# FiLM of three batches started during the last attention heads of a Perceiver layer, on one Trainium2 core

**Profile.** The page is one execution under the profiler, slowest core; times in us unless marked ns, Lnnn a source line. Parts: engine busy times, 40 slices in busy tenths (PEclk is TensorE's granted clock), DMA queues, the critical chain, the costliest instruction groups (busy, mean ns, idle before and its releaser), DMA issues.

```text
span 876.0 us, 9936 instructions
## 1 busy us (share of the span) xinstructions
PE 680.3 (78%) x3780; PEld 312.1 (36%) x3780; DVE 387.5 (44%) x1204; ACT 262.0 (30%) x556; POOL 222.3 (25%) x137
## 2 busy tenths in 40 slices
PE   5856449738351988984999999977835999999997
PEld 2322125314231533432444444444332333333333
DVE  4947988968972504775100252036353111111104
ACT  2928689478761110000221001137110111001110
POOL 2493976848788100000000010000021000000003
PEclk9976678868585898997899999989957999999999
DMA  9850322404434393000002305000564699999934
GB/s 289 300 210 1 95 73 77 164 1 159 153 117 105 109 399 112 0 1 0 0 1 72 120 1 192 1 0 1 193 243 166 261 372 365 386 376 370 366 110 143
DMA packets 63553, 133.67 MB, mean 153 GB/s; under 512 B 8016, under 2 KB 18192, under 8 KB 62992
## 3 DMA queue, kind: packets, MB, share of 16 engines
q1 hardware_dynamic: 59104, 123.65, 39.1%
q0 software_dynamic: 1920, 6.29, 2.5%
q10 hardware_dynamic: 2480, 3.08, 1.1%
HBM read 122.59 MB, written 8.32 MB: 149 GB/s over the span
## 4 chain that ended last, share of the span: by engine, by line
PE 63%; DVE 14%; ACT 9%; DMA 7%; POOL 4%; issue 3%; SPq 1%; DVEq 0%; ACTq 0%; POOLq 0%
PE PS L1322 7%; PE PS L1458 6%; PE PS L1328 6%; PE PS L1476 6%; PE PS L1289 5%; PE PS L1126 4%; PE PS L1159 4%; PE PS L1482 3%; PE PS L1345 3%; PE PS L1463 3%; DMA AR<-in_ctxT 3%; PE PS L1202 3%; DVE AR L883 2%; PE PS L1176 2%; DMA token_rows<-AR 2%
## 5 line engine op out<-in xcount | busy, mean ns | idle before, releaser
L394 POOL TENSOR_TENSOR RS<-VE,CST 128x1 f32<-128x1 f32 (+2 forms) x19 | 12.2, 644 | 342.7 <-DVE VE L805 336.2
L1176 PE MATMUL PS<-AR,QT 32*128 32x512 f32 x128 | 45.3, 792 | 48.3 <-ACT AR L558 47.8
L1159 PE MATMUL PS<-AR,WK 128*128 128x512 f32 x96 | 53.7, 715 | 22.5 <-DMA AR<-in_ctxT 22.5
L1095 DVE COPY AR<-PS 128x512 f32<-128x512 f32 x10 | 6.8, 691 | 138.3 <-PE PS L1126 138.3
L842 DVE MAX8 KA<-AR 128x8 f32<-128x64 f32 x512 | 66.4, 212 | 1.3 <-issue 1.0
L1289 PE MATMUL PS<-AR,TT 128*128 128x512 f32 x128 | 60.0, 625 | 2.2 <-ACT TT L698 2.2
L1322 PE MATMUL PS<-TT,AR 128*128 128x512 f32 x128 | 57.5, 612 | 0.7 <-issue 0.7
L536 ACT ACTIVATE TT<-PS 128x512 f32<-128x512 f32 x12 | 7.2, 597 | 169.9 <-PE PS L1126 169.9
L525 POOL DMA_INDIRECT AR<-expert_rows,SLU x8 | 8.3, 1037 | 194.4 <-DMA expert_rows<-TT 192.2
L1476 PE MATMUL PS<-AR,TT 128*32 128x512 f32 x512 | 56.4, 592 | 0.8 <-issue 0.8
L1126 PE MATMUL PS<-CST,AR 128*128 128x128 f32 x152 | 25.4, 306 | 40.8 <-DMA AR<-token_rows 18.9
(11 more groups left out here) (275 smaller groups left out, 1202.7 us busy)
## 6 DMA issues: line engine op xcount, KB each, us to landing
AR<-in_w SPq DMA_DIRECT2D x32, 2048.0 KB, 12.5
AR<-in_ctxT SPq DMA_DIRECT2D x16, 768.0 KB, 8.4
AR<-in_ctx SPq DMA_DIRECT2D x16, 768.0 KB, 7.5
AR<-in_W SPq DMA_DIRECT2D x2, 4096.0 KB, 20.5
token_rows<-AR SPq DMA_DIRECT2D x1, 2560.0 KB, 15.0
AR<-token_rows SPq DMA_DIRECT2D x5, 512.0 KB, 6.8
X<-in_x SPq DMA_DIRECT2D x2, 1024.0 KB, 5.5
AR<-AR POOLq DMA_DIRECT2D x8, 256.0 KB, 3.8
```

The lines of the kernel that those rows point to most:

```text
L1159: last = mm(PS[:, 4 + n % 2, :], WK[:, j, :], CXT[slot][:, j, :], start=j == 0, stop=j == KV - 1)
L1176: mm(PS[:, 2 * (k % 2) + j, :], QT[r, t], KT[b % 2][r, cols], start=True, stop=False)
```

**Timings so far.**

| | us |
|---|---|
| median of 3 runs (873.22 to 873.89) | 873.84 |
| the profiled execution, its own time | 877.79 |
| its span, first to last instruction | 876.0 |
| busy in the span: PE / DVE / ACT / POOL | 680.3 / 387.5 / 262.0 / 222.3 |
| mean granted TensorE clock (share of full) | 0.871 |

**Computes.**

```python
Q = (x_text @ Wq); K = (x_vision @ Wk)
scores = einsum(Q, K) / sqrt(32)
topv, topi = top_k(scores, 32); probs = softmax(topv)
attn_mean = scattered probs, mean over the 4 heads
c_t = attn_mean @ (x_vision @ Wv)
x = layernorm(x_text) * g_norm_in + b_norm_in
scale_in, shift_in = split(c_t @ W_film_in + b_film_in)
x = x * (1 + mod_gate * scale_in) + mod_gate * shift_in
y = s4d(x)                       # convolution by a kernel made of exp(dt*A), via DFT matrices
scale_out, shift_out = split(c_t @ W_film_out + b_film_out)
y = y * (1 + mod_gate * scale_out) + mod_gate * shift_out
xt = x_text + y
h = layernorm(xt) * g_ffn + b_ffn
xt = xt + gelu(h @ W1 + b1) @ W2 + b2
```

**Modification.**

`c_t` is made in two parts: for batches 0 to 2 (384 columns) as soon as their `CCT` is there, and for batch 3 (128 columns) later. FiLM-in and transform of batch 0 now stand on PE ahead of the fourth batch's `lags(3)`, `attended_rows(3)` and `context_rows(3)`; the fourth batch's context product and the spectrum follow, then FiLM-in of batch 1. The biases of both FiLMs come from two matmuls of one row each into the accumulating banks, the gate is folded in when ACT copies `c_t`, and DVE no longer handles them. The normalized text with its gain and bias is made by ACT (L706) and POOL (`gains`) ahead of time, the fourth quarter's `powers` moves from POOL to DVE (`last_powers`), the scale of FiLM-out is copied by ACT, gain and bias of the feed-forward layer norm move into ACT's copy of the transposed columns (`ffn_columns`), and `columns(b - 1)` moves behind the inverse of batch b. At the start, `exponentials(0)` moves forward on ACT, ctxT pieces 4 and 5 move forward on SP, and the statistics of the normalized text are taken early. Weights lie elsewhere in memory and are loaded earlier.

On ACT, in the first phases, before. `L566` to `L576` are `exponentials(0)`, `L546` copies keys, `L628` text columns, `L682` queries, and `L558` x8 with L615 after it are the scores of phase 2 and the first `powers`.

Eight activations stand ahead of `exponentials(7)`. The diff, cut to its core ("@@" and a word name the engine's function):

```diff
@@ sync queue
+            for n in (4, 5):
+                eng.wait_ge(S_["kt_ps"], n - 3)
+                load_ctxT(n)
             for n, a in ((2, "C_re"), (3, "C_im")):
...
-            for n in (4, 5):
-                eng.wait_ge(S_["kt_ps"], n - 3)
-                load_ctxT(n)
+            load(GFF[:, :], I["g_ffn"], "ld_small")
+            load(BFF[:, :], I["b_ffn"], "ld_small")
             eng.wait_ge(S_["zero"], 1)
...
-            eng.wait_ge(S_["s_ps"], GC * NPH)
-            load(WFI[:, :, :], I["W_film_in"].rearrange("(k p) n -> p k n", p=P), "ld_wfi")
+            eng.wait_ge(S_["s_ps"], GC * (NPH - 2))
+            for k in range(KD):
+                load(WFI[k], I["W_film_in"][k * P:(k + 1) * P, :], "ld_wfi")
...
+            eng.wait_ge(S_["s_ps"], GC * NPH)
+            load(WV[:, :, :], I["Wv"].rearrange("(k p) n -> p k n", p=P), "ld_wv")
...
+            eng.wait_ge(S_["masked"], NT - 2)
+            for k in range(2):
+                load(WFO[k], I["W_film_out"][k * P:(k + 1) * P, :], "ld_wfo")
+            eng.wait_ge(S_["masked"], NT)
...
-            eng.wait_ge(S_["g_ps"], 4)
             load(W1[:, :, :], I["W1"].rearrange("(k p) n -> p k n", p=P), "ld_w1")
...
+            eng.wait_ge(S_["x3"], B)
             load(W2[:, :, :], I["W2"].rearrange("(k p) n -> p k n", p=P), "ld_w2")
@@ gpsimd
+            def gains(b):
+
+                eng.wait_ge(S_["xn"], b + 1)
+                link(eng.tensor_tensor(XL[:, b, :], XL[:, b, :], G_IN, ALU.mult))
+                eng.tensor_tensor(XL[:, b, :], XL[:, b, :], B_IN, ALU.add).then_inc(S_["xlg"], 1)
...
-                if k == 0 and q:
+                if k == 0 and 1 <= q < 4:
                     powers(q - 1)
...
+                if i == NT - 1:
+                    eng.wait_ge(S_["ld_vin"], 32)
+                    gains(0)
+            for b in range(1, B):
+                gains(b)
@@ scalar
-            eng.wait_ge(S_["ld_small"], 16 * 5)
-            link(eng.activation(TM[:, :], TM8[:, :], ACT.Copy))
-            for m in range(NPH + 3):
+            eng.preload_act_table_set("natural_log_exp_and_others")
+            for m in range(NPH + 1):
                 q, late = divmod(m, 2)
-                if 1 <= m <= NPH:
+                if 2 <= m:
                     exponentials(m - 1)
...
+                    if q == 3:
+                        eng.wait_ge(S_["nb"], 1)
+                        eng.wait_ge(S_["masked"], NT - 3)
+                        for b in range(B):
+                            eng.activation(XL[:, b, :], XT[:, b, :], ACT.Identity, bias=NB2[:, b:b + 1],
+                                           scale=RS2[:, b:b + 1]).then_inc(S_["xn"], 1)
+                        eng.wait_ge(S_["ld_bf"], 64)
...
                         if m + 1 < NPH:
                             scores(m + 1, part)
+                        if m == 0 and part[0]:
+                            exponentials(0)
                         if q + 1 < B:
                             context_keys(q + 1, part)
...
+            eng.wait_ge(S_["ct_ps"], 1)
+            eng.wait_ge(S_["masked"], NT - 4)
+            for k in range(KD):
+                eng.activation(CTT[:, k, 0:3 * T], PS[:, k, 0:3 * T], ACT.Copy, scale=MG[:, 0:1])\
+                   .then_inc(S_["ct_sb"], 1)
+            attended_rows(3, range(4))
+            attended(3)
...
+            def ffn_columns(b):
+
+                eng.wait_ge(S_["th_ps"], b + 1)
+                for k in range(KD):
+                    last = eng.activation(TT[:, k, b * T:(b + 1) * T], PS[:, 5, k * P:(k + 1) * P], ACT.Identity,
+                                          bias=BFF[:, k:k + 1], scale=GFF[:, k:k + 1])
+                last.then_inc(S_["th_sb"], 1)
@@ vector
+            def modulate(b):
+
+                xl = XL[:, b, :]
+                eng.wait_ge(S_["xlg"], b + 1)
+                eng.wait_ge(S_["fi_ps"], b + 1)
+                link(tt(xl, PS[:, 0, :], xl, mul))
+                tt(xl, xl, PS[:, 1, :], add).then_inc(S_["x2"], 1)
+
+            def last_powers():
+
+                eng.wait_ge(S_["swap"], 32 * 4)
+                a1, a2 = (v[:, 3 * P:4 * P].unsqueeze(2).broadcast_to([P, P, LA]) for v in (A1, A2))
+                link(tt(PM, PM, a1, mul))
+                link(tt(PW, PW, a2, mul))
+                tt(PM, PM, PW, sub).then_inc(S_["powers"], 1)
+
+            modulate(0)
+            last_powers()
+            diagonal(3)
...
-                    normal(XT, b - 1, 3 + b, VEC["g_ffn"], VEC["b_ffn"], "xl")
+                    normal(XT, b - 1, 3 + b, done="xl")
...
-                link(film(U[1], PS[:, 6, :], BFO[:, 0, :]))
-                link(film(U[3], PS[:, 7, :], BFO[:, 1, :]))
+                eng.wait_ge(S_["s_out"], b + 1)
                 eng.wait_ge(S_["y_ps"], b + 1)
@@ tensor
-            for m in range(NPH + 3):
+            for m in range(NPH + 1):
...
+            def film(b, w, bank, row, sem):
+
+                for j in range(2):
+                    r = slice(row + 32 * j, row + 32 * j + 1)
+                    mm(PS[:, bank + j, :], c("ones")[r, :], BF[r, :], start=True, stop=False)
+                for j in range(2):
+                    for k in range(KD):
+                        last = mm(PS[:, bank + j, :], CTT[:, k, b * T:(b + 1) * T], w[k][:, j * D:(j + 1) * D],
+                                  start=False, stop=k == KD - 1)
+                last.then_inc(S_[sem], 1)
...
+            eng.wait_ge(S_["cct_sb"], 3)
...
+                    last = mm(PS[:, k, 0:3 * T], WV[:, j, k * P:(k + 1) * P], CCT[:, j, 0:3 * T],
+                              start=j == 0, stop=j == KV - 1)
...
+            film_in(0)
+            transform(0)
+            lags(3)
+            attended_rows(3, range(4))
+            context_rows(3)
+            attended(3)
...
+                    last = mm(PS[:, 0, k * T:(k + 1) * T], WV[:, j, k * P:(k + 1) * P], CCT[:, j, 3 * T:B * T],
+                              start=j == 0, stop=j == KV - 1)
...
+            film_in(1)
...
+            film_out(0)
+            inverse(0)
+            for b in range(1, B):
+                transform(b)
                 if b + 1 < B:
-                    film(b + 1, WFI, 4, "fi_ps")
...
+                    film_in(b + 1)
+                film_out(b)
+                inverse(b)
+                if b >= 2:
+                    eng.wait_ge(S_["th_sb"], b - 1)
+                columns(b - 1, 5, 0, "th_ps")
```

More of the change, by code:

```diff
@@ L671, in _ @@
                         powers(q)
+                    if q == 3:
[5 more added lines that the diff above has]
+                        eng.wait_ge(S_["ld_bf"], 64)
+                        for r in (0, 64):
+                            eng.activation(BF[r:r + 1, :], BF[r:r + 1, :], ACT.Identity,
+                                           bias=c("one")[r:r + 1, :], scale=MG[r:r + 1, 0:1]).then_inc(S_["bf"], 1)
+                        for r in (32, 96):
+                            eng.activation(BF[r:r + 1, :], BF[r:r + 1, :], ACT.Copy,
+                                           scale=MG[r:r + 1, 0:1]).then_inc(S_["bf"], 1)
                 else:
@@ L913, in _ @@
                                   ALU.subtract, ALU.mult).then_inc(S_["xt"], 1)
+            count[0] += 1
+            for b in range(B):
+                eng.wait_ge(S_["xt"], b + 1)
+                link(eng.bn_stats(out=BN[:, b, :], in_=XT[:, b, :]))
+            for b in range(B):
+                link(eng.bn_aggr(out=MV2[:, b, :], in_=BN[:, b, :]))
+            eng.tensor_scalar(VE2[:, :], MV2[:, :, 1], EPS, None, ALU.add).then_inc(S_["var"], 1)
             eng.wait_ge(S_["ld_a"], 16 * 4)
@@ L1214, in lags @@
                 eng.wait_ge(S_["powers"], q + 1)
+                eng.wait_ge(S_["steps"], q + 1)
                 if q:
@@ new lines, in film_in, with film_out, transform @@
+            def film_in(b):
+                if b:
+                    eng.wait_ge(S_["x2"], b)
+                eng.wait_ge(S_["ct_sb"], KD if b < 1 else KD + 1)
+                film(b, WFI, 0, 0, "fi_ps")
+            def film_out(b):
+                eng.wait_ge(S_["x3"], b)
+                film(b, WFO, 6, 64, "fo_ps")
+            def transform(b):
+                eng.wait_ge(S_["x2"], b + 1)
+                eng.wait_ge(S_["yf"], b)
+                for n, m in enumerate(("fxa", "fxb")):
+                    last = mm(PS[:, 2 + n, :], c(m), XL[:, b, :], start=True, stop=True)
+                last.then_inc(S_["xf_ps"], 1)
@@ L1282, in _ @@
             last.then_inc(S_["ct_ps"], 1)
-            eng.wait_ge(S_["ct_sb"], KD)
-            eng.wait_ge(S_["ld_wfi"], 16)
-            def film(b, w, bank, sem):
-                for j in range(2):
-                    for k in range(KD):
-                        last = mm(PS[:, bank + j, :], TT[:, k, b * T:(b + 1) * T], w[:, k, j * D:(j + 1) * D],
-                                  start=k == 0, stop=k == KD - 1)
-                last.then_inc(S_[sem], 1)
```

(1 more changed line is left out.)

186 lines of the change are left out of this document (80 added, 106 removed).

**Forecast.** Two chains of waits bound the kernel: ACT at the start; POOL, then PE and DVE at the end. Start -7.1 and end -19.2 sum to -26.3 us, scaled by 0.1, against the median 873.84: 847.5, range 837 to 861.

**Effect.** Faster: a run takes 2.8% less time than it did.

The changed kernel takes **849.04 us** (median of 4 runs, 847.89 to 852.72), the kernel before 873.87 beside it: ratio 0.9716, 95% interval 0.9676 to 0.9756, 24.8 us less. Profile against profile it is 850.08 against 877.79 (spans 848.3 and 876.0), 27.7 us less. The prediction had 847.5 for the median and 851.5 for this profile.

What follows compares the result with a forecast made beforehand.

Steps and rivals of the forecast that it cites:

- Start, -7.1: At the start: exponentials(1) begins 8.6 us earlier, less 1.5 us for SP; bounds +3.5 and -8.6.
- The 1.5 us that I set against it for SP: At the start: the zero store, issued later on SP, delays ctxT piece 6 and the queries by 1.5 us.
- What is won by 90.27 stays won: From the start of exponentials(1), each phase hangs on the one before, so the start's gain lasts through the heads.
- The eight activations, 4.2: ACT's four 512-wide and four one-partition rows ahead of exponentials(7): 2.1 us for each four.
- c_t 9.7, film 0 9.85: On PE: c_t of three batches 7.7 us plus 2.0 for low clock; film 0 a 1.0 bias pair plus 8.85 cold.
- The fourth batch: Behind film 0: last_powers 4.1, lags(3) 1.9, 4.5 to the context product, then 12.6; 14.0 us later than before.
- Rival 3: At the end: PE stays warm in the denser order, 7 us more won, 840.5; chance 0.13.
- the sum of 142: At the end: the feed-forward begins 142 us after the last `powers` on ACT.
- The bias pair, 1.0: On PE ahead of each film: two bias matmuls in different row groups take 1.0 us; other bound 1.72 + 0.12.
- rival 2: Bias pairs go one after the other and tile height changes drain: 8 us back, 855.5; chance 0.12.
- 20 us a batch: Batches 1 and 2 at the end: transform 1.7, two films 15.8, inverse 1.7, columns 0.7, 19.9 us each.
- Rivals 4 and 5: 4: PE at 1.2 GHz over seven films, 895, chance 0.06; 5: film 0 held past last head's sum, about 861, 0.04.

Runs made afterwards that it cites:

- experiments 1 and 11: 1: changed kernel with exponentials(0) back at its old place on ACT, 858.66 us; 11: kernel before with only exponentials(0) moved forward, loads and end old, 866.06 us.
- experiment 12: The best version with one line more, POOL waiting for the end of its own second half of the steps in `magnitudes`: 831.8 us against 832.17.
- experiment 5: Changed kernel with both bias matmuls of a film taken from one partition, the shift's bias replaced by the gain's: 858.93 us.
- experiment 4: Changed kernel with FiLM-in and transform of batch 0 behind the fourth batch's context product and the spectrum on PE, c_t still early: 847.16 us.
- Experiment 6: Changed kernel with the feed-forward columns of the batch before put back between FiLM-in and FiLM-out of each batch on PE: 860.85 us.
- the best version: Changed kernel with c_t as two and two batches, last_powers waiting for POOL's last sum, lags behind the fourth batch's transposes, batch 0's transform beside the CC wait: 832.17 us.
- experiment 10: Changed kernel with five matmuls whose result nobody reads on PE ahead of its wait for ctxT piece 6: 854.73 us.
- experiment 2: Changed kernel with the loads of ctxT pieces 4 and 5 back behind C_re, C_im and the small vectors on SP: 852.84 us.

**Why the prediction was right.**

**Start, -7.1: right, -7.5.** The sum rested on the queries being what phase 2 waits for; experiments 1 and 11 bear it out. The 1.5 us that I set against it for SP were not spent there (37.24 against 37.48 of before); 0.7 us were on the copy of the queries (65.11 against 64.40), behind keys that took 8.09 us instead of 7.26 (granted clock from 50 to 56: 0.53, before 0.66), and 0.4 in the scores of phase 2 behind it. The size was right for a reason that wasn't, which is luck.

**"What is won by 90.27 stays won": nearly.** Until `exponentials(5)` 8.6 us are there, then 6.5. Mask 10 took 5.01 us instead of 3.08: the change took a wait from POOL that the prediction gave no price (experiment 12).

**The eight activations, 4.2: 6.0.** I gave all eight the 0.52 of PSUM copies; the rows of 128 partitions take 0.73, and those of one partition as long, 0.73 to 0.81. Of the terms that came out too small this is the largest. (2.1 + 2.1 was also carried on as 4.3.)

**c_t 9.7, film 0 9.85:** c_t 10.95, film 0 8.2 with its pair. The low clock came once, in c_t (0.76), and not again up to the last inverse.

**The fourth batch:** last_powers 3.7 (4.1), lags 1.0 (1.9), transposes to context product 3.2 (4.5), context product 10.6 (12.6). Those of PE are shorter by the full clock (1.00; before 0.50 in the lags and 0.76 from 284 to 303); `last_powers` is a DVE time, three products of 1.22 us. Rival 3 is true from 278 on. The terms that came out too large (film 0 and these four, 6.3 us) and too small (activations, c_t and its copy, the batches, the tail, 4.8 us) cancel to 1.5 us in the sum of 142, which came to 140.5. That the sum is nearer than its terms is luck.

**The bias pair, 1.0: 1.06;** rival 2 falls by experiment 5. Of the drain at a change of tile height that the Trainium skill's "TensorEngine Tiling (Array Packing)", Tiling Modes, Key Properties, tells of, these rows leave room for 0.2 us in a pair (1.06 against 2 x 0.43).

**20 us a batch: right** (331.19, 351.30, 371.42). But it is no gain. The transforms of batches 1 and 2 before:

```profile
351.68 1.88 PE L1298 MATMUL PS<-AR,CST 128*128 128x512 f32 x4
...
370.62 1.88 PE L1298 MATMUL PS<-AR,CST 128*128 128x512 f32 x4
```

Batch 1 took 18.9 us before and takes 20.1 now (batch 2: 19.0 and 20.1). Where PE is the bound, two bias pairs of 1.06 us cost a batch more than the waits for DVE ahead of the columns that are gone (1.1 and 1.2 us). What is won in the batches lies in batch 3, which takes 19.4 us from its transform to the feed-forward matmul (371.42 to 390.81) instead of 28.5 (389.63 to 418.13). **Rivals 4 and 5** didn't come: the clock is 1.00 over all seven films behind the fourth batch, and film 0 waited for ACT's copy alone.

What the replay did right without my saying why: it charged film 0 in front of the fourth batch at its full price. The gain of the end is not that FiLM begins early (experiment 4). By the rows it is that c_t fills PE's wait for POOL, that POOL has no `powers(3)` ahead of its sums (the last of which ends 24.4 us behind ACT's last `powers` instead of 27.5), and that DVE no longer stands in front of the last batch's film. Experiment 6 shows the last of these; the first two no run takes back, so their shares are read from the rows and not shown.

Small slips in the sums of the rivals change neither forecast nor range: 873.8 - 19 is 854.8, 848 + 48 is 896, and rival 3 with a start of -8.6 gives 839.

**What to carry to other kernels.**

Replay the chain with the durations of the trace, place by place; a sum of that kind held to 2 us in 140 although single terms were off by up to 2 us, in part because errors of both signs cancelled. Moving work forward pays only where the engine would wait: ask what is then late behind it, as film 0 made the fourth batch late. Work that moves from another engine to the one that bounds a stage costs there what it takes, as the bias pairs did in batches 1 and 2. And where DVE and POOL slow each other, a wait between them can be worth more than the overlap: the step that kept DVE quiet, with two moves on PE, brought 7.5 of the 17 us by which the best version beats the changed kernel.

**What the runs showed that I had not expected.**

- DVE and POOL slow each other: 3.3 against 1.22 us for a product on DVE, 6.44 against 4.64 for a sum on POOL, 5.10 against 0.48 for a one-partition row. Which of the two goes first turned on a gap of 0.08 us. The Trainium skill, "SBUF — State Buffer", SBUF: two separate sides, says that these two engines share a pair of ports: a POOL instruction, or a DVE instruction of certain kinds (one in a two-port mode, or one with two SBUF inputs beside a POOL instruction that reads SBUF), holds it to its end if it starts first, and the other is blocked. The row of 5.10 us that ended with POOL's steps, and the mask that went first in experiment 12, agree. The rows add that a DVE operation that waits is not always next: that row waited through two POOL steps on end (253.61 to 258.26), and mask 10, issued at 203.25 during a step, also through the product behind it (to 206.1).
- With a wait of PE filled by matmuls that nobody needs the clock was higher there (1.00 for 0.53) and lower some ten us later (0.64 for 1.00), and the kernel took 5.7 us more.
- A store issued 3.6 us later behind full queues let SP go on at the same time (37.24 and 37.48). The time of issue does not decide alone: issued at 26.85 in experiment 10 and at 26.81 in experiment 2, it let SP go on at 37.08 and at 38.95.
